# Two DMA queues for the copies of each layer's first head, rows of ones copied by DMA, and both parts' instruction orders computed anew

### Which function is being tuned?

```python
# stage 1 (S=1024, D=128, H=16, DH=8, NB=32)
qb = softmax(einsum('bshf,hfn->bshn', q, Whq)); kb = softmax(einsum('bshf,hfn->bshn', k, Whk))
logits = einsum('bqhf,bkhf->bhqk', q, k) / sqrt(DH) + 0.1 * einsum('bqhn,bkhn->bhqk', qb, kb)
out = einsum('bhqk,bkhf->bqhf', softmax(logits), v) @ Wo       # then relu MLP of 512
# stage 2, l in range(4) (NH=16, NKV=4, HD=64)
q = q * c + rot_half(q) * sn;  k = k * c + rot_half(k) * sn    # rot_half swaps the halves of 64
attn = softmax(q @ k.T / sqrt(HD) + causal_bias)
x = clip(x + (attn @ v) @ wo[l]);  x = clip(x + moe(rms(x)))   # wg, wu, wd of 8 experts
x = x + layernorm(stage2(layernorm(x)))
```

### What was edited?

The first head of each layer (n == 0) has two of the four `rbp` copies and two of the four query copies issued by ScalarE instead of SyncE. GpSimd sets only `kst[0]` to one; two DMAs copy its row 120 into the other two stacks. The product that makes `bd` is moved behind the identity, the `earlier` masks and a memset; the mask copies wait in addition for the first transposed input. The third pass's TQ copies in the plan follow two more steps, some costs in the plan are other numbers, and the leads and slacks of both parts are replaced, so the order of every engine may differ. The tables of leads, long lists of numbers, are cut here.

```diff
@@ -400,22 +400,22 @@
...
-OPENING_SLACK = {"vector": 620, "tensor": 170, "sync": 920, "scalar": 100, "gpsimd": 780}
...
+OPENING_SLACK = {"vector": 190, "tensor": 130, "sync": 8840, "scalar": 30, "gpsimd": 3200}
-NETWORK_SLACK = {"tensor": 140, "scalar": 420, "vector": 130, "gpsimd": 470, "sync": 5290}
...
-NETWORK_TURNING = 3290
+NETWORK_SLACK = {"tensor": 140, "scalar": 370, "vector": 190, "gpsimd": 530, "sync": 7730}
...
+NETWORK_TURNING = 4120
@@ -527,7 +527,7 @@
     halves = range(HALVES)
 
     for c in halves:
-        stage("land", ("X", c), 2600 + 600 * c)
+        stage("land", ("X", c), 3800 + 1700 * c)
         centre(0, c, ("land", ("X", c)))
     for c in halves:
         root(1, c)
@@ -581,7 +581,8 @@
                 stage("gpsimd", ("TL", p, s), 1857, ("scalar", ("TC", p, s)))
             free = attended(p - STACKS, 1) if p >= STACKS else None
             stored = ("land", ("QD", HALVES - 1))
-            stage("sync", ("TQ", p, s), 3700 - 1800 * s, free, stored, ("scalar", ("VC", HALVES - 1)))
+            stage("sync", ("TQ", p, s), 3700 - 1800 * s, free, stored, ("scalar", ("VC", HALVES - 1)),
+                  *((("tensor", ("TK", 1, HG - 1)), ("land", ("TD", 0, 0))) if p == 2 else ()))
             if (p, s) == (0, 1):
                 continue
             stage("sync", ("TD", p, s), 5000, ("scalar", ("TH", p, s)), free, ("land", ("JR", 0)) if p == 1 else None,
@@ -602,7 +603,7 @@
         banks(("J", o), ("scalar", ("J", o)))
         stage("scalar", ("J", o), 160, ("tensor", ("J", o)), ("land", ("JR", o - 2)) if o > 1 else None)
         stage("scalar", ("JR", o), 300, ("scalar", ("J", o)))
-        stage("land", ("JR", o), 2500, ("scalar", ("JR", o)))
+        stage("land", ("JR", o), 3500, ("scalar", ("JR", o)))
         if o == LATE:
             break
         for kt in range(NT):
@@ -726,15 +727,17 @@
             key = w != 1 if k else w == 2
             if (l, n) == (0, 1):
                 attended = ("tensor", ("Row", "V", LATE, NT - 1))
-            stage("scalar", ("H", l, n, w), 522 * (1 + key), (adder(l, n), ("A", l, n, w)), older and ("land", ("Q", *older)), attended)
+            stage("scalar", ("H", l, n, w), 522 * (1 + key) + 1200 * (n == 0 and w == 1), (adder(l, n), ("A", l, n, w)), older and ("land", ("Q", *older)), attended)
             if key:
                 stage("vector", ("K", l, n, w), 604, ("scalar", ("H", l, n, w)))
             else:
                 stage("gpsimd", ("L", l, n, w), 1225, ("scalar", ("H", l, n, w)), ("gpsimd", ("Zero", n)) if l == 0 and n < 2 else None)
             if w == 2:
-                stage("sync", ("R", l, n), 2500, ("vector", ("P", l, n, w)), older and (adder(*older), ("A", *older, 2)))
-                stage("land", ("R", l, n), 3400, ("sync", ("R", l, n)))
-                stage("sync", ("Q", l, n, 0), 3500, ("scalar", ("H", l, n, 1)))
+                stage("sync", ("R", l, n), 2500 if n else 1250, ("vector", ("P", l, n, w)), older and (adder(*older), ("A", *older, 2)))
+                if n == 0:
+                    stage("scalar", ("R", l, n), 1200, ("vector", ("P", l, n, w)), older and (adder(*older), ("A", *older, 2)))
+                stage("land", ("R", l, n), 3400, ("sync", ("R", l, n)), ("scalar", ("R", l, n)) if n == 0 else None)
+                stage("sync", ("Q", l, n, 0), 3500 if n else 1750, ("scalar", ("H", l, n, 1)))
                 stage("sync", ("Q", l, n, 1), 1150, ("gpsimd", ("L", l, n, 1)), ("sync", ("Q", l, n, 0)))
                 stage("land", ("Q", l, n), 4000, ("sync", ("Q", l, n, 1)))
         elif what == "M":
@@ -1272,6 +1275,9 @@
                 sp.dma_start(cluster_w[:, i, :], w.rearrange("h f n -> (h f) n")).then_inc(s_w1, 16)
             for i, mask in enumerate((mask_q_in, mask_k_in)):
                 sp.dma_start(masks32[:, i, :], mask).then_inc(s_masks, 16)
+            sp.wait_ge(s_const, N_EPS + 1)
+            for r in range(1, STACKS):
+                sp.dma_start(kst[r][120:121, :, :].bitcast(F32), kst[0][120:121, :, :].bitcast(F32)).then_inc(s_ones, 16)
 
             def put(s, r, row, h, src, whole=True):
 
@@ -1324,7 +1330,7 @@
                     if p >= STACKS:
                         sp.wait_ge(s_qk1, (TURN[p - STACKS, 1] + 1) * N_S1)
                     elif p == 0:
-                        sp.wait_ge(s_const, N_EPS + STACKS)
+                        sp.wait_ge(s_const, N_EPS + 1)
                         sp.wait_ge(s_qd, 64 * HALVES)
                     elif r == 2:
                         sp.wait_ge(s_kt, 2 * HG)
@@ -1432,13 +1438,13 @@
                         if u == 0:
                             sp.wait_ge(s_qk1, (TURN[2, 1] + 1) * N_S1)
                         sp.wait_ge(s_rp, 6 * u + 6)
-                        for c in range(4):
+                        for c in range(4 if n else 2):
                             to, of = c * 32, (c ^ 1) * 32
                             sp.dma_start(rbp[to:to + 32, :, :], rb[of:of + 32, :, :]).then_inc(s_rot, 16)
                     elif what == "Q" and part[0] == 0:
 
                         sp.wait_ge(s_hi, hi_before(l, n) + (3 if k else 2))
-                        for e in range(2):
+                        for e in range(2 if n else 1):
                             for r in range(2):
                                 pairs = qt[:, 0, :].rearrange("p (w n) -> p w n", w=2) if k else qt[:, :, :]
                                 sp.dma_start(stack(qs1[j], l)[r * HD:(r + 1) * HD, e:GQ:2, :].bitcast(F32), pairs[e * HD:(e + 1) * HD, :, :].bitcast(F32)).then_inc(s_dup, 16)
@@ -1470,17 +1476,9 @@
                             pattern=[[-1, P]], channel_multiplier=1).then_inc(s_const, 1)
             for k in range(3):
                 g.memset(eps[:, k:k + 1], (1e-5, 1e-6, 1e-5 * 1e-6)[k]).then_inc(s_const, 1)
-            for r in range(STACKS):
-                g_.wait_ge(s_const, N_EPS + r)
-                g.memset(kst[r][96:P, :, :].bitcast(F32), 1.0).then_inc(s_const, 1)
-                if r == 0:
-                    g_.wait_ge(s_const, N_EPS + 1)
-                    g_.wait_ge(s_w1, N_W1)
-                    g_.wait_ge(s_own, 1)
-                    g.tensor_tensor(bd[:, :, :].rearrange("p s (h n) -> p s h n", h=H1), cluster_w[:, :, :].unsqueeze(2).broadcast_to([P, 2, H1, NB]),
-                                    own_head[:, :].unsqueeze(1).unsqueeze(3).broadcast_to([P, 2, H1, NB]), ALU.mult).then_inc(s_bd, 1)
-                    g_.wait_ge(s_bd, 1)
-            g_.wait_ge(s_const, N_EPS + STACKS)
+            g_.wait_ge(s_const, N_EPS)
+            g.memset(kst[0][96:P, :, :].bitcast(F32), 1.0).then_inc(s_const, 1)
+            g_.wait_ge(s_const, N_EPS + 1)
             g.memset(identb[:, :], 0.0).then_inc(s_cs2, 1)
             g.memset(ones32[:, :], 1.0).then_inc(s_cs2, 1)
             for e in range(E):
@@ -1491,7 +1489,12 @@
             g_.wait_ge(s_cs2, 2 + 2 * E)
             g.affine_select(out=identb[:, :], in_=identb[:, :], compare_op=ALU.not_equal, fill=1.0, base=0,
                             pattern=[[-1, P]], channel_multiplier=1).then_inc(s_masks, 1)
+            g_.wait_ge(s_w1, N_W1)
+            g_.wait_ge(s_own, 1)
+            g.tensor_tensor(bd[:, :, :].rearrange("p s (h n) -> p s h n", h=H1), cluster_w[:, :, :].unsqueeze(2).broadcast_to([P, 2, H1, NB]),
+                            own_head[:, :].unsqueeze(1).unsqueeze(3).broadcast_to([P, 2, H1, NB]), ALU.mult).then_inc(s_bd, 1)
             g_.wait_ge(s_masks, 32 + 1)
+            g_.wait_ge(s_xt, HALVES)
             g.tensor_copy(maskq[0][:, CH - P:CH], masks32[:, 0, 0:P]).then_inc(s_cs2, 1)
             g.tensor_copy(maskq[1][:, :], masks32[:, 0, P:P + CH]).then_inc(s_cs2, 1)
             g.tensor_copy(maskk[0][:, 0, :], masks32[:, 1, 0:P]).then_inc(s_cs2, 1)
@@ -1837,6 +1840,18 @@
                         if u:
                             a.wait_ge(s_dup, 80 * u)
                         act(qt[:, 0 if k else w, :], ra[:, w, :], ACT.Copy).then_inc(s_hi, 1)
+                    if n == 0 and w == 1:
+                        a.wait_ge(s_hi, hi_before(l, n) + (3 if k else 2))
+                        pairs = qt[:, 0, :].rearrange("p (w n) -> p w n", w=2) if k else qt[:, :, :]
+                        for r in range(2):
+                            nc.scalar.dma_start(stack(qs1[0], l)[r * HD:(r + 1) * HD, 1:GQ:2, :].bitcast(F32), pairs[HD:P, :, :].bitcast(F32)).then_inc(s_dup, 16)
+                elif what == "R":
+
+                    l, n = i
+                    a.wait_ge(s_rp, 6 * head_at(l, n) + 6)
+                    for c in range(2, 4):
+                        to, of = c * 32, (c ^ 1) * 32
+                        nc.scalar.dma_start(rbp[to:to + 32, :, :], rb[of:of + 32, :, :]).then_inc(s_rot, 16)
                 elif what == "Ge":
                     g = i[0]
                     a.wait_ge(s_rv, N_ROUTE * g + N_LOGITS)
@@ -2014,7 +2029,8 @@
                     if kt == 0 and h == 0:
```

(16 more changed lines are left out.)

### What does the profiler show before the change?

One profiled execution on the slowest core, in us unless ns is written; L12 is line 12 of the kernel. 1 busy time (PEld: TensorE's weight loads), 2 busy tenths in 40 slices (PEclk: granted clock), 3 DMA queues, 4 the chain that ended last, 5 costly groups with the idle time before them and its releaser, 6 DMA issues.

```text
span 1520.1 us, 34545 instructions; the slowest of 8 cores (1508.6 to 1520.1 us)
## 1 busy us (share of the span) xinstructions
PE 1379.3 (91%) x13404; PEld 948.4 (62%) x13404; DVE 1060.9 (70%) x1937; ACT 862.1 (57%) x1578; POOL 803.7 (53%) x642
## 2 busy tenths in 40 slices
PE   4899999868999999988999999988999999976976
PEld 3455555436666787656666777666667787644655
DVE  5877776467859765686859864778859765656844
ACT  5277667857554656646444656657444656543753
POOL 5243000063766986245667887246667986223961
PEclk9699999979989999998999999999999999986998
DMA  4456102042513202564323101664313202633202
GB/s 110 66 122 139 29 2 67 22 111 60 134 35 89 58 2 60 165 156 106 78 57 92 43 17 47 164 162 112 92 44 92 57 3 60 159 103 89 66 1 63
DMA packets 94418, 119.15 MB, mean 78 GB/s; under 512 B 22360, under 2 KB 62720, under 8 KB 94256
## 3 DMA queue, kind: packets, MB, share of 16 engines
q1 hardware_dynamic: 94000, 116.88, 31.9%
q10 hardware_dynamic: 256, 0.07, 0.0%
HBM read 47.70 MB, written 2.33 MB: 33 GB/s over the span
## 4 chain that ended last, share of the span: by engine, by line
PE 52%; DVE 17%; POOL 14%; issue 6%; ACT 5%; DMA 5%; SPq 2%; POOLq 0%; DVEq 0%; ACTq 0%
POOL xw L1553 10%; PE psA L2253 6%; PE psA L2231 5%; PE psA L2002 4%; PE psA L2200 4%; DVE mxp L2607 4%; PE psA L2020 4%; PE psA L2232 4%; PE psA L2314 4%; PE psA L2031 4%; PE psA L2148 4%; PE psA L2150 3%; PE psA L2149 3%; DVE psA L2604 3%; POOL rab L1570 2%
## 5 line engine op out<-in xcount | busy, mean ns | idle before, releaser
L1788 ACT ACTIVATE prob<-psA 128x512 f32<-128x512 f32 x480 | 268.0, 595 | 234.2 <-PE psA L2232 179.8
L1553 POOL TENSOR_TENSOR xw<-xw,prob 128x512 f32<-128x512 f32 x284 | 368.3, 1297 | 46.5 <-ACT prob L1788 11.8
L2253 PE MATMUL psA<-prob,vv 128*32 128x128 f32 x7680 | 253.6, 276 | 4.4 <-DVE inner L2726 1.8
L2253 PEld LDWEIGHTS psA<-prob,vv 128*32 128x32 f32 x7680 | 203.3, 110 | 48.0 <-issue 42.0
L2231 PE MATMUL psA<-qs,ks 128*128 128x512 f32 x480 | 212.5, 443 | 14.2 <-DMA qs<-mrow 9.9
L2200 PE MATMUL psA<-ks,qs 128*128 128x512 f32 (+3 forms) x624 | 195.6, 400 | 13.0 <-ACT psA L1801 4.1
L1553 POOL TENSOR_TENSOR xw<-prob 128x512 f32<-128x512 f32 x92 | 118.8, 1294 | 147.5 <-ACT prob L1788 106.6
L2232 PE MATMUL psA<-qs,ks 128*128 128x512 f32 x480 | 191.9, 400 | 0.0
L2498 DVE TENSOR_REDUCE mxp<-psA 128x1 f32<-128x1024 f32 x128 | 152.5, 1219 | 46.4 <-PE psA L2002 45.3
L1584 POOL TENSOR_TENSOR el<-est,eh 128x512 fp32r<-128x512 f32 x56 | 73.3, 1312 | 192.2 <-ACT eh L1857 192.1
L1696 ACT ACTIVATE pr<-psA 128x512 f32<-128x512 f32 x256 | 135.8, 604 | 39.7 <-PE psA L2020 36.7
(11 more groups left out here) (224 smaller groups left out, 2409.4 us busy)
## 6 DMA issues: line engine op xcount, KB each, us to landing
qs<-qt SPq DMA_DIRECT2D x96, 256.0 KB, 4.2
rbp<-rab SPq DMA_DIRECT2D x112, 192.0 KB, 3.5
spread<-routing_weights SPq DMA_DIRECT2D x48, 256.0 KB, 3.9
est<-in_L_ffn_wg SPq DMA_DIRECT2D x56, 128.0 KB, 2.7
est<-in_L_ffn_wu SPq DMA_DIRECT2D x56, 128.0 KB, 3.2
ed<-in_L_ffn_wd SPq DMA_DIRECT2D x56, 128.0 KB, 3.3
qs<-qs SPq DMA_DIRECT2D x24, 256.0 KB, 4.8
qst<-thi SPq DMA_DIRECT2D x24, 128.0 KB, 2.5
```

The lines of the kernel that those rows point to most:

```text
L1553: g.tensor_tensor(total, before, prob[:, x % PLACES, :], ALU.add).then_inc(s_su, 1)
L1788: act(prob[:, x % PLACES, :], psS[:, x % 2, :], ACT.Exp, scale=float(HD) ** -0.5).then_inc(s_ex, 1)
L2253: ins = mm(psO[T % 2][h * QD:(h + 1) * QD, e * P:(e + 1) * P], vv[:, kt, v0:v0 + QD], prob[:, x % PLACES, h * P:(h + 1) * P], start=(kt == ...
```

### How long did it take before?

| | before |
| --- | --- |
| median of 3 runs | 1524.62 us (1522.69 to 1526.13) |
| the profiled execution, its own time | 1521.92 us |
| span of its slowest core (core 3) | 1520.1 us |
| spans of the 8 cores | 1508.6 to 1520.1 us |
| granted TensorE clock of the cores, share of full speed | 0.949 to 0.963 |
| busy, share of the span: PE / PEld / DVE / ACT / POOL | 91% / 62% / 70% / 57% / 53% |
| chain that ended last: PE / DVE / POOL / issue / ACT / DMA / SyncE's queue | 52% / 17% / 14% / 6% / 5% / 5% / 2% |

### Did it help?

Run time stayed within half a per cent, down by 0.36%.

The ratio of the changed kernel to the kernel before is 0.9964, with a 95% interval of 0.9947 to 0.9981: some 5.5 us off about 1527 us. Its median is 1521.07 us in 14 runs, beside 1527.14 us before in 14. In some executions of most kernels one die or both ran at a lower granted clock and the time was some per cent longer (1605.71 and 1642.12 us here), and ratios and mean spans leave these out. The profiled execution of before (1521.92 us) happened to be a short one of its kernel: its eight cores have a mean span of 1513.3 us, while the same mean over the 63 executions of that kernel that the later comparisons use is 1517.8 us. So the two profiles end within a microsecond of each other, and the difference has to be read from many runs, and from stages.

A forecast was written before the change was run, and what follows sets the result against it. TensorE, busy 91% of the span, was taken to bound most of the time, except each layer's start, bound by a chain of waits through the exchange. 1524.6 - 4.8 - 2.5 + 1.5 = 1518.8, about 1519 us, range 1506 to 1532 us.

The forecast's parts named there:

- the second DMA queue, to which it gave all: Start of each layer: half of the exchange issues and query copies on ScalarE, saving 4.8 us and about 2.5 us.
- the memsets taken from GpSimd and the later product for `bd` cancel: Opening: two memsets leave GpSimd, but the product for `bd` moves behind small memsets; the two cancel.
- the opening's new order as zero: Opening: new orders have a sign the profile doesn't show; counted as zero, within a spread of some 8 us.
- the new orders as zero with a spread of 8 us: All new orders: their sign isn't shown by the profile; counted as zero with a spread of some 8 us.
- four times 1.2 us: Start of the four layers: last exchange issued about 1.2 us sooner in each, 4.8 us in all.
- 2.5 us more for the query copies: Layer starts: query copies count only in part, 1.7 us once or twice, about 2.5 us saved.
- the landings and all behind them unchanged: Layer starts: the exchange's landings of 3.7 to 4.9 us and GpSimd's three additions of 3.76 us stay.
- the last query copy about 1.7 us sooner: Layer start: with half of the four query copies on ScalarE, the last is issued about 1.7 us sooner.
- The 1.5 us taken back for ScalarE's own issues: Each layer: ScalarE pays 2.9 us of issues where it has other work; 1.5 us added back in all.
- The forecast of zero: Network's layers: new orders counted as zero, their sign not shown by the profile, spread some 8 us.
- The way to a slower time: Each layer: new orders or ScalarE's issues before exponentials leave TensorE waiting 2 to 3 us, about 1532 us; slower: 0.23.

### Why was the prediction right or wrong?

The time was forecast at 1519 us and came out at 0.9964 of the kernel before, about 1521 us: the direction and the size were right, the reasons were not, and that the number was met is luck. The gain comes from the opening, which the prediction had set to zero; the second DMA queue, to which it gave all, gained nothing when it was added alone. The "mean span" below is that of the eight cores over all executions compared, with its standard error in brackets.

- **Main cause: the opening.** With the new opening alone the kernel takes 0.9967 of the time before [0.9952 to 0.9982]; with everything new but the opening it takes 0.9999 [0.9981 to 1.0016]. On the mean span the opening is worth 4.6 us (0.5) in one pair of kernels and 4.1 us (0.7) in the other. The prediction had said that the memsets taken from GpSimd and the later product for `bd` cancel, and had counted the opening's new order as zero. Both steps failed.

- **One part is the opening's order.** It takes 2.0, 3.3, 1.9 and 3.0 us off the mean span in the four pairs of kernels that differ in it alone, about 2.6 us (0.4). In its stage this much can be read: the opening's 256 score products feed its softmax, other products give the row maxima, and 222 and not 219 of the score products stand ahead of the last product of the maxima, in every kernel with the new order. On the cores that no memset held (33 with each order, from five kernels each) that last product starts no sooner, at 274.4 us against 273.6 us. The 225th score product comes 6.5 us and not 8.8 us after it, at 280.9 us against 282.4 us, and the first attention step of layer 0 begins at 333.3 us against 334.8 us. That accounts for 1.5 of the 2.6 us; where the rest arises is open, and which of the new leads does it was not tried. The prediction counted the new orders as zero with a spread of 8 us; the sign could have been looked for at the end of the opening, whose rest after the maxima is on the chain.

- **The other part is GpSimd holding VectorE.** While GpSimd filled 32 x 4096 elements of a key stack (3.5 us), VectorE's operation on 128 x 4 elements took 3.27 us instead of 0.16 us and ended with the memset: the core was held. This struck 14 of 40 cores in the profiles of five kernels with three memsets, and none of 40 in the five with one. Held cores started the products of the maxima 4.5 us later than the others of their execution, and their spans were 4.7 us longer (1.2). As an estimate from these rows, 14/40 of 4.7 us is 1.6 us of mean span; the four pairs that differ in the memsets gave 1.3, 2.6, 1.1 and 2.2 us, about 1.8 us (0.4). That the order is worth more than this is likely and not shown: the two differ by 0.8 us (0.7). These pairs also differ in the place of the product for `bd` and in the wait of the mask copies. The product started at 8.2 to 10.6 us with three memsets and at 8.6 to 9.9 us with one, so its place explains little; the wait was not tried alone. On all 14 held cores VectorE's operation began inside the second of the three memsets, and on the other 26 it had been done before that memset began. Both begin after landings that differ from core to core, so one core of a single profile need not show it. The Trainium skill, "SBUF — State Buffer", section "SBUF: two separate sides", states that VectorE and GpSimd share one pair of ports as an exclusive lock, held for a whole instruction. The trace agrees with it: the held operation ended at 14.76 us, the memset at 14.75 us. The page also states that an operation of VectorE with two inputs in SBUF competes only with one of GpSimd that reads SBUF; here such operations took 0.16 us under the second memset and 1.90 us behind the product for `bd`, which agrees too.

- **The second queue: four times 1.2 us and 2.5 us more for the query copies.** The prediction had the issues shortened and the landings and all behind them unchanged. The issues were shortened as forecast (the last exchange of layer 0 was issued 1.2 us sooner), but with the queue alone in the kernel before the time was 1.0005 [0.9989 to 1.0022], and the stretch from the first exchange issue to the first attended step summed to 137.65 us over the four layers against 137.57 us. Two reasons are in the trace. With the queue alone the addition on GpSimd began 0.35, 0.32, 0.43 and 0.35 us sooner after the first issue in the four layers (medians of eight cores), 1.5 us together and not 4.8: in layer 0 the addition began 4.7 us after the last issue and no longer 3.8 us. And the transfer that ends the wait, the row of maxima, stands in SyncE's queue behind the copies of the second head, which were not split: in the changed kernel the chain spends 325.92 us to 330.47 us in SyncE's issues, while that row had been ready at 327.95 us. The copies of the first head had been issued 19 us earlier. The prediction's step "the last query copy about 1.7 us sooner" was nearly right (the issues of the four took 1.93 us and no longer 3.34 us) and off the path. In the final orders the queue may be worth something: with it undone there the mean span rose by 2.2 us (1.0), while the stretches grew by only 0.5 us; this stays unsettled. The 1.5 us taken back for ScalarE's own issues were not measured apart.

- **The network's new orders: zero.** The forecast of zero held for them and the queue together: 0.6 and 0.1 us off the mean span (0.6 each). Behind it stand two effects of opposite sign. The stretches from a layer's first exchange issue to its first attention step shorten by 2.6 us together, and layer 0 takes 162 to 163 us from its first attended step to its middle one in the five kernels with the network's new orders, and 157 to 159 us in the five with the old ones (medians of eight cores). Without the second queue the new network orders even cost 2.1 us (1.0).

- **The way to a slower time** that the prediction named, ScalarE stopping in line for its issues and TensorE waiting 2 to 3 us more in each layer, did not happen: with the queue alone the mean span rose by 0.7 us (0.8).

### What carries over to other kernels?

When a change joins several edits, a sum that meets the measured time proves none of its terms: switch the parts apart, in both directions, and compare the mean of all cores over many runs, since the slowest core of one execution scatters by some 4 us, as much as was to be found. Before shortening issues at a wait, follow the chain to the last transfer and see what stands ahead of that one in its queue. Long fills on GpSimd should be kept away from the short dependent operations of VectorE that start a kernel: here the hold struck a third of the cores, at least one of the eight in each of the five profiles, and the slowest core sets the time.

### What did the runs show of the hardware?

- A VectorE operation of 128 x 4 elements takes 0.16 us alone, 1.3 to 1.9 us when it is held beside a GpSimd product of 128 x 1024 (1.91 us), and up to 3.46 us beside a memset of 3.5 us. With three memsets 35% of the cores met the memset (14 of 40), in kernels that differ elsewhere.
- Two queues that issue at once do not quite halve the issue time. In layer 0, two exchange copies took 1.43 us on SyncE and 1.20 us on ScalarE at the same time, against 2.48 us for four on one queue. In layer 1 of the changed kernel, core 4, they took longer:

```profile
653.54 1.92 SPq L1443 DMA_DIRECT2D rbp<-rab  x2
653.54 1.91 ACTq L1854 DMA_DIRECT2D rbp<-rab  x2
```

  That is not the second queue's doing: with the same orders and one queue the four issues took 3.34 us there, and 2.5 us in the kernel before.

- The landing of the exchange varies more than its issue can save: for layer 1 it was 3.76 us in the kernel before (core 3) and 6.92 us in the changed kernel (core 4). With the network's new orders and one queue the addition of layer 1 began 7.9 us after the first issue, with the old orders and two queues 5.4 us (medians of eight cores), so the long landing goes with the orders and not with the queue.
